# Gate stage of a fused attention and FFN kernel: the clip of x on GpSimd, five products of a pair of groups there, and x rounded earlier in odd groups

## The chip, the cores and the metric

The kernel runs on one core of a Trainium2 chip. The metric is the device time of one execution in microseconds (us); the median of three executions of the kernel before is 351.85 us (351.82 to 353.21). The engines are TensorE (PE; its weight loads are PEld), VectorE (DVE), ScalarE (ACT), GpSimd (POOL) and SyncE (SP).

## The reference, cut to what matters

```python
x = x + xattn(layernorm(x), ctx, Wq, bq, Wk, bk, Wv, bv, Wo, bo)
x = x + ffn(layernorm(x), clip_x, clip_down, w_gate, w_up, w_down)

def ffn(x, clip_x, clip_down, w_gate, w_up, w_down):       # x: 32 x 128 x 256, 704 hidden columns
    def act_q(v, c):
        scale = sigmoid(c) * max(abs(v)) / 127
        return clip(round(v / scale), -128, 127) * scale
    xq = act_q(x, clip_x)
    gate = xq @ weight_q(w_gate).T
    up = xq @ weight_q(w_up).T
    h = act_q(silu(gate) * up, clip_down)
    return h @ weight_q(w_down).T
```

The change lies in the FFN between `xq` and the largest absolute value of `silu(gate) * up`. Both maxima are over the whole tensor, so nothing of `h` can be rounded before all of it is there.

## The kernel before

The attention of the 32 batches fills the first 258 us or so. It leaves the normalised x in SBUF as `Z` (128 tokens of a batch on the partitions, 256 channels in a row). The gate stage (about 264 to 313 us) goes over eight groups g = 0 to 7 of four batches (512 tokens). The down stage after it rounds h and multiplies by `w_down`; the change leaves it alone.

For one group the gate stage does this. ScalarE rounds the group's x to int16 (`round_x`, L869, `xs16`, 128x1024), and VectorE clips it to bf16 (`clip_x`, L1321, `xs`). TensorE turns it with eight transposes (`turn_x`, L651) into a PSUM bank, and VectorE copies that into `xqT` (`copy_xT`, L1335). Rounding and clipping are done for group g + 2 during group g, the transposes and the copy for g + 1. TensorE then makes five chunks of 128 hidden columns, m = 0 to 4: for each two gate matmuls (L662) into one of two banks, and two up matmuls (L668) into one of three banks. The last 64 hidden columns of two groups are done together in odd groups after chunk 0, as the shared chunks (L682, eight pairs of matmuls on half of the columns each).

ScalarE applies SiLU to each gate chunk (`silu`, L875; L891 for the shared one) and writes `Hb`. The product with the up chunk is made on VectorE straight from PSUM (`product`, L1359; `shared_product`, L1366), or, as GpSimd does not read PSUM here, from a copy that ScalarE makes (`upc`, L881) on GpSimd (L1021). `GP` lists the chunks that go to GpSimd: 1, 3 and 4 of each group, and only 1 and 3 of the last. VectorE then takes the largest absolute value of every chunk (`largest`, L1350).

Every engine runs its own list in the order written, with semaphores between them. ScalarE in a group: silu 0, in odd groups the shared silu, silu 1 and copy 1, `round_x(g + 2)`, silu 2, silu 3 and copy 3, silu 4 and copy 4. VectorE in a group: product 0, `largest(g - 1, 3)`, `copy_xT(g + 1)`, in odd groups the shared product, product 2, `clip_x(g + 2)`, `largest(g - 1, 4)`, `largest(g, 0, 3)` over three chunks at once, in odd groups `largest(g, 5)`. GpSimd: products 1, 3, 4, and ahead of product 3 it waits for VectorE's `clip_x(g + 2)`. TensorE: gate and up 0, in odd groups the shared chunks, gate and up 1, `turn_x(g + 1)`, then chunks 2 to 4. The gate matmuls of a chunk wait for the silu two chunks back (its bank), the up matmuls for whoever read the up chunk three back.

Of the kernel before, what the change touches and what calls it, by code (L numbers as in the profile page):

```python
# [18 lines left out]
ALU = mybir.AluOpType  # L19
# [20 lines left out]
NG = B // G  # L40
# [57 lines left out]
def xattn_ffn(nc, x, ctxT, Wq, Wk, Wv, Wo, vectors, w_gate, w_up, w_down, consts, out):  # L98
    with ExitStack() as stack:
# [6 lines left out]
        def sem(name):  # L106
# [58 lines left out]
            "pool_h pool_y "  # L165
# [129 lines left out]
        GP = [(1, 3, 4)] * (NG - 1) + [(1, 3)]  # L295

        def up_read(i):

            g, m = divmod(i, 5)
            if m in GP[g]:  # L300
                return "act_up", 3 * g + GP[g].index(m) + 1
            return "dve_h", 2 * g + m // 2 + 1

        def multiplied(g, m):
            if m in GP[g]:
                return "pool_h", 3 * g + GP[g].index(m) + 1
            return "dve_h", 2 * g + m // 2 + 1
# [90 lines left out]
        def _(eng):  # L398
# [241 lines left out]
            def turn_x(g, tiles=range(G)):  # L640
# [4 lines left out]
                eng.wait_ge(s["dve_xc"], g + 2 if g else 1 + tiles[0] // 2)  # L645
# [83 lines left out]
        def _(eng):  # L729
# [128 lines left out]
            def round_x(g):  # L858
# [8 lines left out]
                elif g < NG:  # L867
                    wait(eng, s["dve_xc"], g if g > 1 else 0)
# [3 lines left out]
            def silu(g, m):  # L872
# [4 lines left out]
                if m in GP[g]:  # L877
                    k = GP[g].index(m)
                    eng.wait_ge(s["pe_up"], 5 * g + m + 1)
                    wait(eng, s["pool_h"], 3 * (g - 1) + k + 1)  # L880
# [6 lines left out]
            for g in range(NG):  # L887
                silu(g, 0)
                if g % 2:
                    eng.wait_ge(s["pe_shared"], g // 2 + 1)  # L890
# [3 lines left out]
                round_x(g + 2)  # L894
# [23 lines left out]
        def _(eng):  # L918
# [94 lines left out]

            for g in range(NG):
                for k, m in enumerate(GP[g]):
                    if m == 3 and g + 2 < NG:

                        eng.wait_ge(s["dve_xc"], g + 4)
                    eng.wait_ge(s["act_silu"], 5 * g + m + 1)
                    eng.wait_ge(s["act_up"], 3 * g + k + 1)  # L1020
                    eng.tensor_tensor(hidden(g, m), hidden(g, m), upc[k][:, :], ALU.mult).then_inc(s["pool_h"], 1)  # L1021
# [7 lines left out]
        def _(eng):  # L1029
# [277 lines left out]
            def clip_x(g):  # L1307

                if g == 0:
                    eng.wait_ge(s["dve_scales"], 1)  # L1310
                    eng.tensor_scalar(xs16[0][:, 2:4, :], Z[:, 2:4, :], small[:, 3:4], None, ALU.mult) \
                       .then_inc(s["dve_xr"], 1)
                    for half in range(2):
                        bs = slice(2 * half, 2 * half + 2)
                        eng.wait_ge(s[("act_xr", "dve_xr")[half]], 1)
                        eng.tensor_scalar(xs[0][:, bs, :], xs16[0][:, bs, :], QMAX, -QMAX - 1,
# [193 lines left out]
```

## Time and profile before

| | us |
|---|---|
| median of three executions | 351.85 |
| profiled execution, its own time | 352.74 |
| its span | 350.8 |
| PE busy | 324.6 (93%) |
| DVE busy | 317.5 (91%) |
| ACT busy | 277.3 (79%) |
| POOL busy | 246.8 (70%) |

The shares are means over stages with different limits, so the gate stage has to be read by itself. In a timeline a row gives the start, then the time (of several instructions in a row from the first start to the last end), the engine, the line and the operation, and in brackets the idle time before it and who ended it. An instruction's duration overlaps its successor's start by about 0.1 us, so the distance between two starts is what one costs a busy engine. Groups of the gate stage can be told by the shared silu (L891), which starts at 270.68, 282.42, 294.15 and 305.50 us, in groups 1, 3, 5 and 7.

### The profile page before, as it was taken

The numbers are of one execution on the slowest core, as the hardware profiler recorded it, in microseconds if no ns is written. First come the engines' busy times: TensorE is split into PE (matmuls) and PEld (weight loads), VectorE is DVE, ScalarE is ACT, GpSimd is POOL, SyncE is SP. The second block draws the span as 40 slices with busy tenths as digits, with TensorE's granted clock in tenths as the row PEclk, the third lists the DMA queues.
The fourth block names the chain that finished last, engine by engine and source line by source line (L and its number), as shares of the span: only waits on it lengthen the run. The fifth ranks groups of instructions, "written<-read, shape, count | busy, mean of one in ns | idle before, by whom it ended". The sixth has DMA issues, their size and how long they took to land.

```text
span 350.8 us, 10842 instructions
## 1 busy us (share of the span) xinstructions
PE 324.6 (93%) x3992; PEld 243.0 (69%) x3999; DVE 317.5 (91%) x633; ACT 277.3 (79%) x525; POOL 246.8 (70%) x419
## 2 busy tenths in 40 slices
PE   7889999999999899999999999999869999987995
PEld 4668787877888678888888888886724443444552
DVE  3789999999999999999899999999977899999997
ACT  3388877898887898888888879886919999929980
POOL 4856688998889799889989899866424575721341
PEclk9999999999999999999999999999989999999999
DMA  6634011110011110011100100000000000000445
GB/s 180 180 111 140 29 34 47 31 29 28 28 36 47 27 31 29 29 34 49 29 28 29 36 17 15 14 13 2 2 0 3 0 3 0 2 0 1 152 149 179
DMA packets 19759, 15.70 MB, mean 45 GB/s; under 512 B 2426, under 2 KB 19452, under 8 KB 19708
## 3 DMA queue, kind: packets, MB, share of 16 engines
q1 hardware_dynamic: 18704, 14.16, 13.3%
q10 hardware_dynamic: 1004, 0.86, 0.9%
q8 instruction: 32, 0.52, 0.6%
q14 instruction: 19, 0.16, 0.1%
HBM read 10.82 MB, written 4.19 MB: 43 GB/s over the span
## 4 chain that ended last, share of the span: by engine, by line
PE 52%; DVE 24%; ACT 10%; issue 9%; DMA 2%; POOL 1%; DVEq 0%; POOLq 0%; ACTq 0%
PE ps_g L530 6%; PE ps_s L501 6%; PE ps_g L550 6%; PE ps_g L450 6%; DVE mx L1037 5%; PE ps_s L483 4%; PE ps_g L434 4%; PE ps_g L436 3%; PE ps_g L461 3%; ACT Hb L875 3%; PE ps_g L462 3%; PE ps_g L402 3%; DMA out<-y 2%; PE ps_g L662 2%; DVE qa L1062 2%
## 5 line engine op out<-in xcount | busy, mean ns | idle before, releaser
L746 ACT ACTIVATE pT<-ps_g 128x512 f32<-128x512 f32 x126 | 65.1, 604 | 22.8 <-PE ps_g L530 22.7
L1037 DVE TENSOR_REDUCE mx<-ps_s 128x16 f32<-128x2048 f32 x32 | 73.3, 2290 | 3.8 <-PE ps_s L501 3.2
L752 ACT ACTIVATE pT<-pT 128x1024 f32<-128x1024 f32 x63 | 67.4, 1070 | 0.0
L1021 POOL TENSOR_TENSOR Hb<-Hb,upc 128x512 f32<-128x512 f32 x23 | 29.0, 1276 | 24.1 <-ACT upc L881 15.3
L938 POOL TENSOR_SCALAR pT<-pT 128x1024 f32<-128x1024 f32 x31 | 32.3, 1041 | 17.6 <-ACT pT L752 16.2
L530 PE MATMUL ps_g<-qa,ka 32*128 32x128 f32 x1024 | 37.5, 282 | 3.1 <-issue 2.3
L530 PEld LDWEIGHTS ps_g<-qa,ka 32*128 32x128 f32 x1024 | 32.2, 186 | 9.0 <-issue 8.9
L501 PE MATMUL ps_s<-km,qT 32*128 32x256 f32 x512 | 34.6, 379 | 3.3 <-ACT xhT L787 2.5
L450 PE MATMUL ps_g<-xhT,wq 128*128 128x128 f32 x256 | 33.9, 275 | 0.6 <-ACT xhT L787 0.6
L550 PE MATMUL ps_g<-pT,vaug 128*32 128x128 f32 x992 | 33.5, 276 | 0.0
L930 POOL TENSOR_TENSOR ka<-km,spare_row 128x512 f32<-128x512 f32 x32 | 33.5, 1046 | 0.0
L483 PE MATMUL ps_s<-wo,attnT 128*128 128x256 f32 x124 | 32.0, 381 | 0.8 <-DVE attnT L1134 0.8
L550 PEld LDWEIGHTS ps_g<-pT,vaug 128*32 128x32 f32 x992 | 25.2, 109 | 10.1 <-ACT pT L746 9.9
L450 PEld LDWEIGHTS ps_g<-xhT,wq 128*128 128x128 f32 x256 | 31.1, 191 | 0.8 <-issue 0.8
L968 POOL TENSOR_TENSOR attn<-o,rc 128x256 f32<-128x256 f32 x31 | 19.6, 631 | 16.4 <-DVE rc L1127 16.4
L781 ACT ACTIVATE km<-ps_g,evenodd 128x256 f32<-128x256 f32 x64 | 26.9, 472 | 3.6 <-PE ps_g L436 3.6
L1062 DVE SCALAR_TENSOR_TENSOR qa<-qT,own_rows,ps_s 128x256 f32<-128x256 f32 x64 | 26.0, 448 | 3.9 <-PE ps_s L512 3.7
L434 PE MATMUL ps_g<-ctx,wk 128*128 128x128 f32 x128 | 28.0, 301 | 0.3 <-ACT pT L746 0.3
L978 POOL TENSOR_TENSOR rstd<-vareps,minus_half 128x1 f32<-128x1 f32 x30 | 28.0, 934 | 0.0
L875 ACT ACTIVATE Hb<-ps_g,gate_scale 128x512 f32<-128x512 f32 x40 | 27.6, 726 | 0.3 <-PE ps_g L662 0.2
L501 PEld LDWEIGHTS ps_s<-km,qT 32*128 32x128 f32 x512 | 24.6, 186 | 4.4 <-issue 3.3
L1026 POOL TENSOR_TENSOR y<-y,X 128x512 f32<-128x512 f32 x7 | 8.9, 1270 | 25.9 <-DVE y L1433 25.9
(179 smaller groups left out, 820.2 us busy)
## 6 DMA issues: line engine op xcount, KB each, us to landing
X<-in_x SPq DMA_DIRECT2D x32, 128.0 KB, 2.3
out<-y SPq DMA_DIRECT2D x15, 256.0 KB, 2.4
ctx<-in_ctxT SPq DMA_DIRECT2D x32, 64.0 KB, 1.8
ctx<-in_ctxT SPq DMA_DIRECT2D x32, 32.0 KB, 2.0
wd_f<-in_w_down SPq DMA_DIRECT2D x1, 704.0 KB, 4.4
wg_f<-in_w_gate SPq DMA_DIRECT2D x1, 640.0 KB, 4.4
wu_f<-in_w_up SPq DMA_DIRECT2D x1, 640.0 KB, 4.5
wq<-in_Wq ACTq DMA_DIRECT2D x1, 256.0 KB, 4.2
```

The source lines that it names most:

```text
L434: eng.matmul(BANK_B[:, c * P:(c + 1) * P], wk[:, 0, c * P:(c + 1) * P], ctx[n.par][:, 0, :], start=True, stop=False)
L450: mm = eng.matmul(BANK_C[:, c * P:(c + 1) * P], wq[:, k, c * P:(c + 1) * P], xhT[:, k, :], start=(k == 0), stop=(k == KC - 1))
L483: mm = eng.matmul(bank[:, 0:C], attnT[:, k, :], wo[:, k, :], start=(k == 0), stop=(k == KC - 1))
L501: mm = eng.matmul(ps_s[:, w, 2 * c * P:2 * (c + 1) * P], qT[b.par][rows, c, :], km[b.par][rows, c, :, :].rearrange("p e t -> p (e t)"), st ...
L530: mm = eng.matmul(bank[:, j * P:(j + 1) * P], ka[b.par][rows, c, e, :], qa[rows, c, e, :], start=True, stop=True)
L550: mm = eng.matmul(strips[32 * j:32 * j + 32, w // 2, w % 2], vaug[m.par][:, head(w, j), :], pT[m.par][:, w, j * P:(j + 1) * P].rearrange(" ...
L746: eng.activation(pT[b.par][:, w, :], STRIPS[w], ACT.Relu, scale=-1.0).then_inc(s["act_neg"], 1)
L752: eng.activation(tiles, tiles, ACT.Exp, scale=-1.0).then_inc(s["act_exp"], 1)
L875: eng.activation(hidden(g, m), ps_gate[i % 2][:, :], ACT.Silu, scale=gate_scale[:, m:m + 1]) \
L930: eng.tensor_tensor(ka[n.par][:, :, :, :], km[n.par][:, :, :, :], row, ALU.add).then_inc(s["pool_ka"], 1)
L1037: eng.tensor_reduce(mx[:, :, :], ps_s[:, :, :].rearrange("p w (j t) -> p w j t", j=4), AX.X, ALU.max).then_inc(s["dve_max"], 1)
L1062: rows = eng.scalar_tensor_tensor(out=qa[:, :, e, :], in0=qT[b.par][:, :, :], scalar=own_rows[:, e:e + 1], in1=shift, op0=ALU.mult, op1=AL ...
```

## The change

- `clip_x` of groups 1 to 7 moves from VectorE to GpSimd, with a semaphore `pool_xc` of its own. GpSimd does it for group g + 2 after product 1 in even groups and ahead of product 1 in odd ones. GpSimd's wait for VectorE's clip goes. Group 0 stays on VectorE (`clip_first_x`).
- GpSimd makes products 1 and 3 of even groups and 1, 3 and 4 of odd ones: five of a pair instead of six, and 20 in all instead of 23. VectorE makes product 4 of even groups, after `largest(g, 0, 3)`. ScalarE's copy 4 of even groups goes; that of group 7 is added.
- In odd groups `round_x(g + 2)` stands on ScalarE before the shared silu instead of after copy 1.
- VectorE takes the maxima of chunks 3 and 4 of an even group in one reduction; in the last group chunks 0 to 2 are taken in one too. There are 24 reductions instead of 30, over the same elements.

```diff
--- before.py
+++ after.py
@@ -162,7 +162,7 @@
             "pool_clip act_exp act_neg act_km act_xt act_v act_q act_misc act_w16 act_wT act_xr act_silu act_silu5 "
             "act_up act_h1 act_xqT "
             "pool_init pool_less1 pool_less2 pool_eps1 pool_rs1 pool_ka xh_done pool_bo pool_attn pool_eps2 pool_rs2 z_done "
-            "pool_h pool_y "
+            "pool_h pool_y pool_xc "
             "pe_small pe_wT pe_xqT pe_gate pe_up pe_shared pe_y").split()}
 
 
@@ -292,19 +292,24 @@
         STRIPS = [bank[:, :] for bank in ps_g]
 
 
-        GP = [(1, 3, 4)] * (NG - 1) + [(1, 3)]
+
+        GP, OWN = ((1, 3), (1, 3, 4)), ((0, 2, 4), (0, 2))
+
+        def gp_count(g):
+
+            return 5 * (g // 2) + (2 if g % 2 else 0)
 
         def up_read(i):
 
             g, m = divmod(i, 5)
-            if m in GP[g]:
-                return "act_up", 3 * g + GP[g].index(m) + 1
-            return "dve_h", 2 * g + m // 2 + 1
+            if m in GP[g % 2]:
+                return "act_up", gp_count(g) + GP[g % 2].index(m) + 1
+            return "dve_h", 5 * g - gp_count(g) + OWN[g % 2].index(m) + 1
 
         def multiplied(g, m):
-            if m in GP[g]:
-                return "pool_h", 3 * g + GP[g].index(m) + 1
-            return "dve_h", 2 * g + m // 2 + 1
+            if m in GP[g % 2]:
+                return "pool_h", gp_count(g) + GP[g % 2].index(m) + 1
+            return "dve_h", 5 * g - gp_count(g) + OWN[g % 2].index(m) + 1
 
         def one(ap):
             return ap.rearrange("p (o t) -> p o t", o=1)
@@ -642,7 +647,10 @@
                 if g == NG:
                     return
                 bank = (ps_o if g or tiles[0] == 0 else BANK_C[:, :]).bitcast(BF16)
-                eng.wait_ge(s["dve_xc"], g + 2 if g else 1 + tiles[0] // 2)
+                if g:
+                    eng.wait_ge(s["pool_xc"], g)
+                else:
+                    eng.wait_ge(s["dve_xc"], 1 + tiles[0] // 2)
                 if g == 1:
                     eng.wait_ge(s["act_xqT"], 1)
                 wait(eng, s["dve_xqT"], g)
@@ -865,7 +873,9 @@
                     eng.copy(xqT[0][:, :, 0:2 * P], ps_o.bitcast(BF16).rearrange("p (k t) -> p k t", k=KC)[:, :, 0:2 * P]) \
                        .then_inc(s["act_xqT"], 1)
                 elif g < NG:
-                    wait(eng, s["dve_xc"], g if g > 1 else 0)
+                    if g == 2:
+                        eng.wait_ge(s["dve_xc"], 2)
+                    wait(eng, s["pool_xc"], g - 2)
                     eng.activation(xs16[g % 2][:, :, :], group(Z, g), ACT.Copy, scale=small[:, 3:4]) \
                        .then_inc(s["act_xr"], 1)
 
@@ -874,10 +884,11 @@
                 eng.wait_ge(s["pe_gate"], 5 * g + m + 1)
                 eng.activation(hidden(g, m), ps_gate[i % 2][:, :], ACT.Silu, scale=gate_scale[:, m:m + 1]) \
                    .then_inc(s["act_silu"], 1)
-                if m in GP[g]:
-                    k = GP[g].index(m)
+                if m in GP[g % 2]:
+                    nth = gp_count(g) + GP[g % 2].index(m)
+                    k = nth % 3
                     eng.wait_ge(s["pe_up"], 5 * g + m + 1)
-                    wait(eng, s["pool_h"], 3 * (g - 1) + k + 1)
+                    wait(eng, s["pool_h"], nth - 2)
                     eng.copy(upc[k][:, :], ps_up[i % 3]).then_inc(s["act_up"], 1)
 
             eng.wait_ge(s["dve_scales"], 1)
@@ -887,11 +898,14 @@
             for g in range(NG):
                 silu(g, 0)
                 if g % 2:
+
+                    round_x(g + 2)
                     eng.wait_ge(s["pe_shared"], g // 2 + 1)
                     eng.activation(hidden(g, 5), ps_t[0][:, :], ACT.Silu, scale=gate_scale[:, 5:6]) \
                        .then_inc(s["act_silu5"], 1)
                 silu(g, 1)
-                round_x(g + 2)
+                if g % 2 == 0:
+                    round_x(g + 2)
                 silu(g, 2)
                 silu(g, 3)
                 silu(g, 4)
@@ -1011,14 +1025,24 @@
                     eng.wait_ge(s["z_done"], m)
                 eng.tensor_tensor(rstd[:, :], vareps[:, :], minus_half[:, :], ALU.pow).then_inc(s["pool_rs2"], 1)
 
+            def clip_x(g):
+
+                if g < NG:
+                    eng.wait_ge(s["act_xr"], g + 1)
+                    wait(eng, s["pe_xqT"], g if g > 1 else 0)
+                    eng.tensor_scalar(xs[g % 2][:, :, :], xs16[g % 2][:, :, :], QMAX, -QMAX - 1,
+                                      ALU.min, ALU.max).then_inc(s["pool_xc"], 1)
+
+            clip_x(1)
             for g in range(NG):
-                for k, m in enumerate(GP[g]):
-                    if m == 3 and g + 2 < NG:
-
-                        eng.wait_ge(s["dve_xc"], g + 4)
+                if g % 2:
+                    clip_x(g + 2)
+                for nth, m in enumerate(GP[g % 2], gp_count(g)):
                     eng.wait_ge(s["act_silu"], 5 * g + m + 1)
-                    eng.wait_ge(s["act_up"], 3 * g + k + 1)
-                    eng.tensor_tensor(hidden(g, m), hidden(g, m), upc[k][:, :], ALU.mult).then_inc(s["pool_h"], 1)
+                    eng.wait_ge(s["act_up"], nth + 1)
+                    eng.tensor_tensor(hidden(g, m), hidden(g, m), upc[nth % 3][:, :], ALU.mult).then_inc(s["pool_h"], 1)
+                    if m == 1 and g % 2 == 0:
+                        clip_x(g + 2)
 
             for g in range(NG - 1):
                 eng.wait_ge(s["dve_y"], 2 * g + 1)
@@ -1304,21 +1328,14 @@
             small_step(eng.tensor_reduce(small[:, 1:2], ps_o[:, 256:256 + P], AX.X, ALU.max))
             small_step(eng.tensor_scalar(small[:, 2:3], small[:, 1:2], sigq[:, 0:1], None, ALU.mult))
             eng.reciprocal(small[:, 3:4], small[:, 2:3]).then_inc(s["dve_scales"], 1)
-            def clip_x(g):
-
-                if g == 0:
-                    eng.wait_ge(s["dve_scales"], 1)
-                    eng.tensor_scalar(xs16[0][:, 2:4, :], Z[:, 2:4, :], small[:, 3:4], None, ALU.mult) \
-                       .then_inc(s["dve_xr"], 1)
-                    for half in range(2):
-                        bs = slice(2 * half, 2 * half + 2)
-                        eng.wait_ge(s[("act_xr", "dve_xr")[half]], 1)
-                        eng.tensor_scalar(xs[0][:, bs, :], xs16[0][:, bs, :], QMAX, -QMAX - 1,
-                                          ALU.min, ALU.max).then_inc(s["dve_xc"], 1)
-                elif g < NG:
-                    eng.wait_ge(s["act_xr"], g + 1)
-                    wait(eng, s["pe_xqT"], g if g > 1 else 0)
-                    eng.tensor_scalar(xs[g % 2][:, :, :], xs16[g % 2][:, :, :], QMAX, -QMAX - 1,
+            def clip_first_x():
+                eng.wait_ge(s["dve_scales"], 1)
+                eng.tensor_scalar(xs16[0][:, 2:4, :], Z[:, 2:4, :], small[:, 3:4], None, ALU.mult) \
+                   .then_inc(s["dve_xr"], 1)
+                for half in range(2):
+                    bs = slice(2 * half, 2 * half + 2)
+                    eng.wait_ge(s[("act_xr", "dve_xr")[half]], 1)
+                    eng.tensor_scalar(xs[0][:, bs, :], xs16[0][:, bs, :], QMAX, -QMAX - 1,
                                       ALU.min, ALU.max).then_inc(s["dve_xc"], 1)
 
             def copy_xT(g):
@@ -1365,38 +1382,37 @@
                     eng.wait_ge(s["pe_shared"], g // 2 + 1)
                     eng.tensor_tensor(hidden(g, 5), ps_t[1][:, :], hidden(g, 5), ALU.mult).then_inc(s["dve_hs"], 1)
 
-            clip_x(0)
+            clip_first_x()
             copy_xT(0)
             eng.tensor_scalar(gate_scale[:, :], wscale[:, 0, :], small[:, 2:3], None, ALU.mult) \
                .then_inc(s["dve_scales"], 1)
             small_step(eng.tensor_scalar(up_scale[:, :], wscale[:, 1, :], small[:, 2:3], None, ALU.mult))
-            clip_x(1)
             for g in range(NG - 1):
                 product(g, 0)
-                largest(g - 1, 3)
+                if g % 2:
+                    largest(g - 1, 3, 2)
+                else:
+                    largest(g - 1, 3)
                 copy_xT(g + 1)
                 shared_product(g)
                 product(g, 2)
-                clip_x(g + 2)
-                largest(g - 1, 4)
-                largest(g, 0, 3)
-                if g % 2:
+                if g % 2 == 0:
+                    largest(g - 1, 4)
+                    largest(g, 0, 3)
+                    product(g, 4)
+                else:
+                    largest(g, 0, 3)
                     largest(g, 5)
             g = NG - 1
             product(g, 0)
-            largest(g - 1, 3)
+            largest(g - 1, 3, 2)
             shared_product(g)
             product(g, 2)
-            largest(g - 1, 4)
-            largest(g, 0)
-            largest(g, 1)
+            largest(g, 0, 3)
             largest(g, 5)
-            product(g, 4)
-            largest(g, 2)
             largest(g, 3)
             largest(g, 4)
-
-            eng.wait_ge(s["dve_hmax"], 3 * NG + 2 + NG // 2)
+            eng.wait_ge(s["dve_hmax"], 2 * NG + 2 * (NG // 2))
             wide = up_scale[:, :].rearrange("p (m o) -> p m o", o=1).broadcast_to([P, M6, NG])
             small_step(eng.tensor_tensor(HMAXS[:, :, :], HMAX[:, :, :], wide, ALU.mult))
             small_step(eng.tensor_reduce(small[:, 0:1], HMAXS[:, :, :].rearrange("p m g -> p (m g)"), AX.X, ALU.max))
```

## Rows read from the trace of the kernel before

**Rows 1.** Windows, groups 3 to 5: window, us, busy (count) of PE, PEld, DVE, ACT, POOL; clock, DMA share, GB/s

```profile
282.42:294.15 11.73, 11.08 (x64) 4.85 (x64) 11.23 (x17) 11.46 (x19) 7.56 (x7) 1.00 0.00 1
```

**Rows 2.** Chain that ended last, in order of time, within the pair of groups 4 and 5

```profile
290.40 0.77 ACT Hb L875
...
291.22 0.60 PE ps_g L662 x2
...
294.15 0.56 ACT Hb L891
```

**Rows 3.** Timeline of ScalarE in group 4 and the start of 5

```profile
288.89 0.66 ACT L881 COPY upc<-ps_s 128x512 f32<-128x512 f32 x1
289.35 1.24 ACT L869 ACTIVATE xs<-Z,small 128x1024 int16<-128x1024 f32 x1
290.40 1.34 ACT L875 ACTIVATE Hb<-ps_g,gate_scale 128x512 f32<-128x512 f32 x2
291.54 0.68 ACT L881 COPY upc<-ps_s 128x512 f32<-128x512 f32 x1
292.01 0.80 ACT L875 ACTIVATE Hb<-ps_g,gate_scale 128x512 f32<-128x512 f32 x1
...
293.05 0.82 ACT L875 ACTIVATE Hb<-ps_g,gate_scale 128x512 f32<-128x512 f32 x1
```

**Rows 4.** Timeline of VectorE in groups 4 and 5

```profile
289.60 0.68 DVE L1359 TENSOR_TENSOR Hb<-ps_s,Hb 128x512 f32<-128x512 f32 x1
...
290.79 0.68 DVE L1335 COPY xqT<-ps_s 128x1024 bf16<-128x1024 bf16 x1
291.39 0.68 DVE L1359 TENSOR_TENSOR Hb<-ps_s,Hb 128x512 f32<-128x512 f32 x1
291.99 0.42 DVE L1321 TENSOR_SCALAR xs<-xs 128x1024 bf16<-128x1024 int16 x1
292.32 2.34 DVE L1350 TENSOR_REDUCE HMAX<-Hb 128x1 f32<-128x512 f32 x2
294.57 0.69 DVE L1359 TENSOR_TENSOR Hb<-ps_s,Hb 128x512 f32<-128x512 f32 x1
...
296.36 0.69 DVE L1366 TENSOR_TENSOR Hb<-ps_g,Hb 128x512 f32<-128x512 f32 x1
297.55 0.69 DVE L1359 TENSOR_TENSOR Hb<-ps_s,Hb 128x512 f32<-128x512 f32 x1 [0.50 <-ACT Hb L875]
```

**Rows 5.** Timeline of GpSimd in group 4

```profile
289.69 1.28 POOL L1021 TENSOR_TENSOR Hb<-Hb,upc 128x512 f32<-128x512 f32 x1 [0.17 <-ACT upc L881]
292.49 2.51 POOL L1021 TENSOR_TENSOR Hb<-Hb,upc 128x512 f32<-128x512 f32 x2 [1.52 <-DVE xs L1321]
```

**Rows 6.** Groups of instructions, whole span: count, busy us, mean ns, idle before by releaser

```profile
L938 POOL TENSOR_SCALAR pT<-pT 128x1024 f32<-128x1024 f32 x31 | 32.3, 1041 | 17.6 <-ACT pT L752 16.2
L1021 POOL TENSOR_TENSOR Hb<-Hb,upc 128x512 f32<-128x512 f32 x23 | 29.0, 1276 | 24.1 <-ACT upc L881 15.3 <-DVE xs L1321 8.8
```

**Rows 7.** Timelines of VectorE and GpSimd in the attention stage, one moment

```profile
208.94 0.68 DVE L1072 TENSOR_SCALAR pT<-pT 128x1024 f32<-128x1024 f32 x1
...
208.43 0.55 POOL L974 TENSOR_TENSOR rstd<-vareps,minus_half 128x1 f32<-128x1 f32 x1
208.94 1.09 POOL L978 TENSOR_TENSOR rstd<-vareps,minus_half 128x1 f32<-128x1 f32 x1
```

**Rows 8.** Timeline of TensorE: the gate matmuls of chunk 3 in group 5

```profile
296.22 0.59 PE L662 MATMUL ps_g<-xqT,wgT 128*128 128x512 bf16 x2
```

**Rows 9.** Timeline of ScalarE: silus 2 and 3 of group 0 and of group 2

```profile
267.01 1.26 ACT L875 ACTIVATE Hb<-ps_g,gate_scale 128x512 f32<-128x512 f32 x2
...
278.67 1.34 ACT L875 ACTIVATE Hb<-ps_g,gate_scale 128x512 f32<-128x512 f32 x2
```

**Rows 10.** Timeline of VectorE: product 0 of group 7, and what follows the stage

```profile
305.97 0.69 DVE L1359 TENSOR_TENSOR Hb<-ps_s,Hb 128x512 f32<-128x512 f32 x1
...
313.34 0.21 DVE L1401 TENSOR_TENSOR HMAXS<-HMAX,up_scale 128x48 f32<-128x48 f32 x1
```

## The prediction, made before the changed kernel ran

> **What bounds the kernel now.** I read the busy shares first, then the windows by stage, then the chain of waits in order of time, and last the timeline of each engine over one pair of groups. The change lies in the gate stage, which works in pairs of an even and an odd group. One pair takes 11.73 us, and in it ACT is busy 11.46, DVE 11.23, PE 11.08 and POOL 7.56 [rows 1]. Three engines are nearly full; POOL has 4 us to spare. What ends last alternates. The chain goes from silu 2 of the even group (290.40) to the gate matmuls of chunk 4 (291.22), through the following matmuls to the shared silu (294.15), and from there along ACT, which is then busy without a gap until the next silu 2 [rows 2, 3]. So the pair is a ring: 3.75 us from silu 2 through PE to the shared silu, and 7.98 us of ACT work after it. ACT's only hole is 293.63 (293.05 plus 0.58) to 294.15, 0.52 us, while PE is at the shared chunks [rows 2, 3]. DVE's only hole is 0.5 to 0.6 us in the odd group, ahead of product 2, which waits for the silu behind `round_x` [rows 4]. After the last group only DVE is left; its list ends at 313.34, and everything after waits for that [rows 10].
>
> **Prices**, as distances between starts. ACT: a silu 0.57 to 0.58, a copy 0.47, a rounding 1.05 [rows 3]. DVE: a product 0.60, the copy of xT 0.60, a clip 0.33, product plus one-chunk reduction 1.19, so the reduction 0.59; the one-chunk and three-chunk reductions together 2.25, so the latter 1.66 and two chunks about 1.13, worked out as 0.59 plus half of 1.07 [rows 4]. POOL: a product 1.28 [rows 6].
>
> **ACT and PE.** (a) One copy less in a pair takes 0.47 off ACT. (b) `round_x` ahead of the shared silu fills the 0.52 hole. Together the ACT part alone would allow 11.73 - 0.52 - 0.47 = 10.74. But the ring now closes elsewhere: from silu 2 of the even group PE has no break. Chunk 3's gate matmuls of the odd group start 5.82 after that silu (290.40 to 296.22) [rows 3, 8], and silu 3 can start 0.62 later (a pair of gate matmuls is out after 0.60 [rows 2]), so at 6.44. Up to there ACT keeps up: silu 0 at 2.28, rounding 2.86 to 3.91, shared silu 3.91 (its matmuls are out at 3.75), silu 1 at 4.49, silu 2 at 5.56. From silu 3 ACT runs on: four more silus and silu 3 itself, that is silus 3, 4, 0, 1 (4 x 0.58), copies 3, 4 and 1 (3 x 0.47) and the even group's rounding (1.05), 4.78 in all. The new ring is 6.44 + 4.78 = 11.2 us, 0.53 less than 11.73. The rounding put ahead delays silu 1 of the odd group; PE's chunk 3 needs its bank at 5.82 and has it at 5.23, so 0.59 of cover is left.
>
> **DVE.** Two clips less (-0.66), one product more (+0.60), one reduction call less (about -0.06): the list of a pair falls from 11.15 to about 11.02, of which the even group has 5.24 (product 0, chunk 3 of g-1, xT, product 2, chunk 4 of g-1, chunks 0 to 2, product 4) and the odd one 5.78. Counted from product 2 of an even group at 0.75, DVE reaches product 2 of the next even group at 11.77; its silu allows 11.95. So DVE waits only 0.2 in a pair and is second in line at once. Product 4, which now sits behind a reduction of 1.66, is done at about 4.3; the up matmuls of the odd chunk 2 want that bank at 5.39. Product 2 of the odd group ends at about 7.9, when the bank is wanted at 7.98: covered, barely.
>
> **POOL.** No row shows a 16-bit clip on POOL. Its price: 1.04 us is a min and max of the same 1024 elements in f32 [rows 6]; below, the 0.42 that DVE takes [rows 4] is an end that no row of POOL speaks for; above, a two-input product costs 1.276 for 512, or 2.5 ns an element, 2.55 for 1024 [rows 6]. I take 1.04, the same operation on the same engine. POOL then works 5 x 1.28 + 2 x 1.04 = 8.5 of 11.2. Even group: product 1 ends at about 0.6, clip 1.6, product 3 from 2.0 (a product starts about 0.8 after its copy does, 288.89 to 289.69 [rows 3, 5]). Odd: the rounding ends at about 4.1, clip to 5.2, products at 5.9, 7.8 and 9.1. Queued behind each clip are the products, and DVE's reductions wait for those: chunk 3 of the even group wanted at 4.8 is there at 3.3, chunk 1 of the odd one wanted at 7.75 is there at 7.15. The transposes want their x at 4.51 and 9.28, against 1.6 and 5.2. The very first clip, ahead of group 0, ends some 0.6 later than on DVE; PE waits at chunk 4 of that group for silu 2 (267.01 [rows 9]) as in every even group, and that hides it. The clip costs nothing up to about 2.2 us. POOL's wait for DVE's clip, 8.8 us in six places [rows 6], goes; nobody waited there.
>
> A DVE instruction of the kind that is moved does disturb POOL: the power of one column takes 0.55, and 1.09 where a `tensor_scalar` of DVE starts with it [rows 7]. After the change no such one is left between POOL's products, and POOL's prices hold. The Trainium skill (SBUF — State Buffer, section SBUF: two separate sides) tells of one pair of ports that the two engines lock by turns for a whole instruction. By that rule the move also takes the last lock out of the stage, which agrees with the sum.
>
> The moved clip costs POOL three times its price on DVE, 1.04 against 0.33 [rows 4, 6]. The Trainium skill (GPSIMD Engine Reference, section Engine selection) speaks against such a move: elementwise work belongs on VectorE. By that rule a pair holds 1.4 us more work in all; it would cost time only if POOL were full, the second and third cases below.
>
> **The sum.** Silu 2 of group 2 starts 11.66 after that of group 0 now [rows 9]; with 0.53 less at 278.14, and that of group 4 at 289.34 (now 290.40). Product 2 of group 4 follows at 290.1 (now 291.39). From there DVE is the chain to the end, without a hole: 3.45 (rest of group 4), 5.78 (5), 5.24 (6), then product 0 of group 7. That puts it at 304.6 (now 305.97). Group 7 now takes 7.37 to 313.34 [rows 10], with eight reductions of one chunk. With product 4 on POOL it will have products 0 and 2 and the shared one (1.80), one reduction of two chunks (1.13), one of three (1.66) and three of one (1.77): 6.36, and 0.1 at its end. POOL is done with the new product 4 at about 309.9, and its reduction starts at 310.4. The list ends at about 311.07 instead of 313.34, 2.27 earlier. For the near miss at 7.98 and the 0.2 between DVE and the ring I take 0.07 off: 2.2 us. PE's stretch of fillers ends earlier by about as much, so what follows moves as a whole. The profiled execution would go from 352.74 to 350.5 (span 348.6); it stood 0.89 above the median, so the median goes from 351.85 to 349.65.
>
> **Rivals.** *POOL's clip is dear, but fits badly* (2.2 to 2.67 us). At 2.55 POOL has 6.4 + 5.1 = 11.5 a pair and is the ring: 0.23 saved in each of three pairs, with part of the last group's gain, about 1.0 us, 350.85. For it: int16 in and bf16 out, of which no POOL row speaks. Against: rows 6 show one-input work at 1.0 ns an element.
>
> *The clip makes POOL the bound and the kernel slower.* This decides from (11.73 - 6.4) / 2 = 2.67 us. If the conversions double the two-input rate (5.1 us), a pair takes 16.6, three pairs lose 14.6, and the time is about 366. Only the missing row speaks for it.
>
> *The ring does not shrink by the full 0.53.* DVE and ring are 0.2 apart, and three banks are handed over with 0.1 to 0.6 of cover. If each miss costs 0.2 to 0.3 a pair, 1.2 to 1.5 us remain: 350.5. For it: DVE's list is full. Against: the timeline before keeps the same prices to 0.02 over whole groups.
>
> *The wait only changes place*: the copy and the hole come back as waits of ACT for PE, and DVE's fewer calls do not count; within 0.5 of before, 351.6.
>
> **How the numbers follow.** I give the forecast 0.62 (own range 349.2 to 350.1), the ring 0.17, the dear clip 0.08, the wait that moves 0.06, the slow POOL 0.07. About 0.5%, 1.76 us, is what a measurement can tell from no change; that is 350.09. Faster 0.63, same 0.29, slower 0.08. The range takes in the forecast, the ring and the dear clip: 349.1 to 351.1. Its low end has DVE's list without its waits in one more pair.
>
> **What the profile would show.** Shared silus 11.2 apart instead of 11.73; POOL's clip at 1.04; no idle of ACT before the shared silu and about 0.3 before silu 3 of odd groups, ended by PE; DVE waiting under 0.3 a pair; its list ending near 311.1; the same 37.5 us after it. A clip above 2.2, DVE waiting for POOL ahead of reductions, or PE waiting for DVE before up matmuls would show it wrong.

## The result and the profile after

Over 22 executions of each on the same chips the median goes from 353.05 to 350.84 us. The ratio is 0.9946, with a 95% interval of 0.9931 to 0.9961: faster by 0.5%. The forecast was 2.2 us less, and between these two medians lie 2.21. It was made from the three executions known then, though, with their median of 351.85. Against that number 350.84 is only 1.0 us less, under half of the forecast, and the named 349.65 was missed by 1.2. Executions of one kernel scatter by 2 us (before: 351.73 to 353.83) and more (after: 349.69 to 353.64), so the traces have to say what the change itself is worth. They say about 1.8 us: the 2.21 between the medians agrees with the forecast by luck.

The page of the changed kernel; its profiled execution took 351.50 us:

```profile
span 349.7 us, 10841 instructions
...
PE 326.1 (93%) x3999; PEld 244.1 (70%) x3999; DVE 314.8 (90%) x623; ACT 276.2 (79%) x522; POOL 250.3 (72%) x423
```

I cut the execution at two instructions. The stage runs from silu 2 of group 0 to the scaling of the maxima (HMAXS). It took 46.33 us before (267.01 [rows 9] to 313.34 [rows 10]) and takes 44.52 after (267.76 to 312.28, shown below), 1.81 less. What follows takes 37.46 and 37.42. What comes ahead of the stage takes 0.75 longer in this profile; 0.60 of that lies in the attention stage, which the change leaves alone, and 0.15 between it and the cut. The last section tells of both. So the spans differ by 1.1 and the stages by 1.8. ScalarE's rows of silus 2 and 3 in group 0 and of silu 2 in group 2:

```profile
267.76 1.26 ACT L885 ACTIVATE Hb<-ps_g,gate_scale 128x512 f32<-128x512 f32 x2
...
278.90 1.31 ACT L885 ACTIVATE Hb<-ps_g,gate_scale 128x512 f32<-128x512 f32 x2
```

The windows view of one pair, from one shared silu to the next, as in [rows 1]:

```profile
282.82:294.00 11.18, 10.79 (x66) 4.92 (x65) 11.05 (x15) 11.00 (x19) 8.40 (x7) 1.00 0.00 1
```

The pair takes 11.18 instead of 11.73 us. ACT is down by 0.46, which is the copy; DVE by 0.18, with two instructions less; POOL is up by 0.84. The chain that ended last, in order of time, over this pair and on to the last row, where it reaches DVE:

```profile
279.69 0.60 PE ps_g L670 x2
...
281.59 0.98 PE ps_g L690 x8
282.57 0.54 PE ps_g L670 x2
...
284.85 0.45 PE ps_g L670 x2
...
285.32 0.02 ACT Hb L885
...
289.19 1.05 ACT xs L879
290.24 0.59 ACT Hb L885
...
296.10 0.66 DVE xqT L1352
```

Before, the chain left PE at the shared chunks for the shared silu [rows 2]. Now it stays on PE through them (L690), through chunks 1 and 2 and up to chunk 3 of the odd group, and passes to ACT at silu 3 (285.32). On ACT's timeline the hole ahead of the shared silu is gone, and a smaller one stands where the forecast put it, ahead of silu 3:

```profile
292.96 1.14 ACT L879 ACTIVATE xs<-Z,small 128x1024 int16<-128x1024 f32 x1
294.00 0.68 ACT L904 ACTIVATE Hb<-ps_g,gate_scale 128x512 f32<-128x512 f32 x1
...
296.50 0.69 ACT L885 ACTIVATE Hb<-ps_g,gate_scale 128x512 f32<-128x512 f32 x1 [0.18 <-PE ps_g L670]
```

From about 296 us the chain is on DVE. Its timeline in groups 4 and 5, then the end of the stage:

```profile
290.31 0.68 DVE L1352 COPY xqT<-ps_s 128x1024 bf16<-128x1024 bf16 x1
290.90 0.68 DVE L1376 TENSOR_TENSOR Hb<-ps_s,Hb 128x512 f32<-128x512 f32 x1
...
297.27 0.68 DVE L1376 TENSOR_TENSOR Hb<-ps_s,Hb 128x512 f32<-128x512 f32 x1
298.08 2.35 DVE L1367 TENSOR_REDUCE HMAX<-Hb 128x3 f32<-128x1536 f32 x2
...
307.91 0.68 DVE L1376 TENSOR_TENSOR Hb<-ps_s,Hb 128x512 f32<-128x512 f32 x1
308.72 3.53 DVE L1367 TENSOR_REDUCE HMAX<-Hb 128x3 f32<-128x1536 f32 x4
312.28 0.21 DVE L1417 TENSOR_TENSOR HMAXS<-HMAX,up_scale 128x48 f32<-128x48 f32 x1
```

Product 2 of group 4 (290.90) follows the copy (290.31) with no wait. From there to HMAXS DVE takes 21.38 us, where the forecast had 20.97 (290.1 to 311.07). The missing 0.4 is in two places: the reduction of chunks 0 to 2 starts 0.81 after product 2 in the odd groups 5 and 7 (297.27 to 298.08, 307.91 to 308.72), and not 0.60.

GpSimd's new clip, from the view of its line (count, shortest, median and longest in ns, first and last start):

```profile
L1033 POOL TENSOR_SCALAR xs<-xs x7: 1039/1039/1040, 265.0 to 294.2; 128x1024 bf16<-128x1024 int16 x7
```

GpSimd's timeline at the start of group 5:

```profile
294.19 1.04 POOL L1033 TENSOR_SCALAR xs<-xs 128x1024 bf16<-128x1024 int16 x1 [0.90 <-ACT xs L879]
295.88 1.27 POOL L1043 TENSOR_TENSOR Hb<-Hb,upc 128x512 f32<-128x512 f32 x1 [0.65 <-ACT upc L892]
```

int16 in and bf16 out costs what f32 did, 1.04 us [rows 6], and nobody but one set of transposes waited for it (0.5 us, in group 0, for the x of group 1). That wait did not reach the path: from the first spread of a maximum to silu 2 of group 0 runs 8 and 9, one with the clip on GpSimd and one without, both take 7.63 us.

### The profile page after: what moved, and what is told of

Same layout as the page of the kernel before. It is cut to its first block, busy times and chain, and to the rows that moved or that the text cites. A ratio compares the mean times of both kernels' runs of the same rounds, so it can differ in the third digit from the quotient of the medians.

```text
span 349.7 us, 10841 instructions
## 1 busy us (share of the span) xinstructions
PE 326.1 (93%) x3999; PEld 244.1 (70%) x3999; DVE 314.8 (90%) x623; ACT 276.2 (79%) x522; POOL 250.3 (72%) x423
## 4 chain that ended last, share of the span: by engine, by line
PE 57%; DVE 23%; issue 10%; ACT 7%; DMA 1%; DVEq 0%; POOL 0%; ACTq 0%; POOLq 0%
PE ps_g L535 6%; PE ps_s L506 6%; PE ps_g L555 6%; PE ps_g L455 6%; DVE mx L1061 5%; PE ps_s L488 4%; PE ps_g L439 4%; PE ps_g L441 3%; PE ps_g L466 3%; PE ps_g L467 3%; PE ps_g L407 3%; PE ps_g L670 2%; PE ps_g L731 2%; DVE qa L1086 2%; ACT Hb L885 2%
## 5 line engine op out<-in xcount | busy, mean ns | idle before, releaser
L1043 POOL TENSOR_TENSOR Hb<-Hb,upc 128x512 f32<-128x512 f32 x20 | 25.3, 1272 | 10.1 <-ACT upc L892 10.1
L1367 DVE TENSOR_REDUCE HMAX<-Hb 128x1 f32<-128x512 f32 (+2 forms) x24 | 26.2, 1123 | 0.7
```

## The experiments

Distances between shared silus are called pairs. The last two columns are the kernel's median, over 22 executions in the first two rows and 4 to 12 in the others, and its ratio to the kernel before, run beside it. Not all rows come from the same chip, and the clock moves the medians, so rows are compared by their stages.

| kernel | pairs | stage | median | ratio (95%) |
|---|---|---|---|---|
| before | 11.74, 11.73, 11.35 | 46.33 | 353.05 | 1 |
| changed | 11.18, 11.18, 10.50 | 44.52 | 350.84 | 0.9946 (0.9931 to 0.9961) |
| 1 shared maximum first | 11.19, 11.19, 10.41 | 44.03 | 350.62 | 0.993 (0.9904 to 0.9956) |
| 2 late rounding | 11.75, 11.74, 11.11 | 45.58 | 352.07 | 0.9969 (0.995 to 0.9989) |
| 3 before, early rounding only | 11.22, 11.33, 10.58 | 45.25 | 351.95 | 0.9962 (0.9942 to 0.9982) |
| 4 six products on GpSimd | 11.22, 11.32, 10.31 | 44.01 | 351.43 | 0.9942 (0.9918 to 0.9966) |
| 5 clip back on VectorE | 11.19, 11.35, 11.23 | 45.45 | 352.05 | 0.9967 (0.9948 to 0.9986) |
| 6 clip twice | 11.19, 11.19, 10.50 | 44.53 | 351.13 | 0.9939 (0.9916 to 0.9963) |
| 7 clip three times | 12.70, 13.13, 12.97 | 50.46 | 357.17 | 1.0113 (1.0079 to 1.0148) |
| 8 changed, more fillers | 11.19, 11.19, 10.50 | 44.53 | 350.54 | 0.9926 (0.9905 to 0.9947) |
| 9 before, more fillers | 11.74, 11.73, 11.34 | 46.31 | 352.31 | 0.998 (0.9971 to 0.999) |
| 10 maxima taken apart | 11.18, 11.19, 10.61 | 44.59 | 351.00 | 0.995 (0.993 to 0.9969) |
| 11 six, shared first, fillers | 11.21, 11.32, 10.29 | 43.90 | 349.79 | 0.9913 (0.9899 to 0.9926) |
| 12 the same, fewer fillers | 11.20, 11.32, 10.30 | 43.91 | 349.23 | 0.9899 (0.9874 to 0.9924) |

**Which part shortens the pairs: runs 2 and 3.** Run 2 takes only the early rounding out of the changed kernel; with it GpSimd's clip of odd groups (the second half of the diff) goes behind product 1.

```diff
-                    round_x(g + 2)
                     eng.wait_ge(s["pe_shared"], g // 2 + 1)
...
                 silu(g, 1)
-                if g % 2 == 0:
-                    round_x(g + 2)
+                round_x(g + 2)
...
-                if g % 2:
-                    clip_x(g + 2)
...
-                    if m == 1 and g % 2 == 0:
+                    if m == 1:
                         clip_x(g + 2)
```

> The changed kernel with the rounding of x back after copy 1 in odd groups (and GpSimd's clip after product 1 there, so that it does not block that product). Theory of the ring: the copy taken out of the even group lies beside TensorE's stretch from silu 2 to the shared chunks, so without the early rounding a pair still takes 11.7 us and ScalarE has its hole of 0.5 (or 0.9 with the copy's place) ahead of the shared silu; stage 45.4 to 45.7. Rival, the sum of ScalarE's work: 0.47 less work a pair gives 11.26, stage 44.5 to 44.7, and the early rounding is worth nothing by itself.

The pairs are back at 11.75 and 11.74, and the stage at 45.58. ScalarE's timeline has its hole again, and a larger one:

```profile
292.30 1.41 ACT L885 ACTIVATE Hb<-ps_g,gate_scale 128x512 f32<-128x512 f32 x2
294.44 0.69 ACT L902 ACTIVATE Hb<-ps_g,gate_scale 128x512 f32<-128x512 f32 x1 [0.73 <-PE ps_g L690]
```

The 0.47 us of the copy that left the even group did not shorten the pair at all; it became idle time. The sum of ScalarE's work, the rival, falls. The 0.75 us that run 2 still gains lie behind the second pair: the third takes 11.11 instead of 11.35, and from the last shared silu to HMAXS 7.32 instead of 7.84.

Run 3 goes the other way: the kernel before, with the rounding moved and nothing else.

```diff
                 if g % 2:
+                    round_x(g + 2)
                     eng.wait_ge(s["pe_shared"], g // 2 + 1)
...
                 silu(g, 1)
-                round_x(g + 2)
+                if g % 2 == 0:
+                    round_x(g + 2)
```

> The kernel before with one edit: in odd groups the rounding of x stands ahead of the shared silu. Clip on VectorE, six products a pair on GpSimd. Theory of the ring: a pair takes 11.2 to 11.3 us, VectorE's hole ahead of product 2 of odd groups goes, and the stage takes 44.5 to 44.8, nearly all of the change's gain. Rival: VectorE's list (11.15 with its two clips) or GpSimd's wait for its clip holds the pair, and the early rounding alone gives under 0.5 us, stage above 45.8.

The first two pairs came out at 11.22 and 11.33, where 11.2 to 11.3 was expected, with the clip on VectorE and six products on GpSimd. The stage of 45.25 missed its 44.5 to 44.8, and is below the 45.8 of the rival. From silu 2 of group 0 to the first shared silu it takes 4.28 us where the kernel before takes 3.67, as the rounding made in group 1 now stands in between, and I had left that out; after the last shared silu it takes 7.84, as before, since DVE's list there is the old one. Moving one line is worth 1.08 of the 1.81 us, and the rest of the change, run 2, 0.75.

**Where DVE's list counts: runs 5, 1 and 10.** Run 5 puts the clip of groups 1 to 7 back on VectorE, after product 2, and GpSimd's wait for it ahead of product 3. The first added line is VectorE's, the rest GpSimd's; the clip's definition, its other calls and the other engines' waits for it are left out here.

```diff
                 product(g, 2)
+                clip_x(g + 2)
...
-                    if m == 1 and g % 2 == 0:
-                        clip_x(g + 2)
+                    if m == 3 and g + 2 < NG:
+                        eng.wait_ge(s["dve_xc"], g + 4)
```

> The changed kernel with one part undone: the clip of groups 1 to 7 is on VectorE again, after product 2, and GpSimd waits for it ahead of product 3. Theory: VectorE's list is what ends the stage, and six clips of 0.33 come back into it (1.98), while the clip now fills the wait of 0.21 between product 2 and the reduction in four groups (-0.84) and a hole of 0.22 goes: stage 45.4 us against 44.52. Rival: the ring of ScalarE and TensorE is the bound and VectorE has room, so the clip's place costs nothing, 44.4 to 44.7.

45.45 us against 45.4. The first pair stays at 11.19, the ring; the second and third grow to 11.35 and 11.23 as DVE falls behind. So the clip on GpSimd is worth 0.9 us, late in the stage. (This overlaps with the 1.08 of the early rounding: DVE's list counts only once the ring is short.)

Run 1 tests the 0.21 us between product 2 and the reduction that reads it.

```diff
                 else:
-                    largest(g, 0, 3)
                     largest(g, 5)
+                    largest(g, 0, 3)
```

(in group 7 as well)

> Stage length here and below: from the start of silu 2 of group 0 to the start of the scaling of the maxima (HMAXS): 46.33 us in the kernel before, 44.52 in the changed one. In the changed kernel the reduction of chunks 0 to 2 starts 0.81 us after product 2 in groups 1, 3, 5 and 7 (0.60 is the price of a product), because it waits for that product to be written. Theory: this 0.21 is what the forecast missed; with the reduction of the shared chunk put between the two, the distance is 0.60 again in all four groups and the stage takes 44.0 to 44.15. Rival: the 0.21 is a wait for GpSimd's product 1 or contention with it; then the gap only moves and the stage stays at 44.4 to 44.6.

DVE's timeline in group 5 of run 1:

```profile
297.26 0.68 DVE L1376 TENSOR_TENSOR Hb<-ps_s,Hb 128x512 f32<-128x512 f32 x1
297.86 2.33 DVE L1367 TENSOR_REDUCE HMAX<-Hb 128x1 f32<-128x512 f32 x2
```

0.60 again, and the stage is 44.03. Run 5 agrees from its side: there the clip stood in between. Run 1 alone would also cover a short wait for GpSimd's product 1, which the reduction reads as well. The changed kernel's trace rules that out: in group 5 this product ends at 297.15 (295.88 plus 1.27, above), before product 2 begins (297.27). So it is the wait for the engine's own product, and not GpSimd.

Run 10 takes the joined reductions apart, six calls more (the second part of the diff is group 7).

```diff
-                    largest(g - 1, 3, 2)
+                    largest(g - 1, 3)
+                    largest(g - 1, 4)
...
-            largest(g, 0, 3)
+            largest(g, 0)
+            largest(g, 1)
+            largest(g, 2)
```

> The changed kernel with its joined reductions taken apart: chunks 3 and 4 of even groups by themselves in odd groups, and in the last group chunks 0 to 2 one by one, six calls more over the same elements. Theory: a call costs 0.055 us of VectorE, and from group 4 on, where VectorE's list ends the stage, four calls lie (one in group 5, three in group 7); in the last group the wait for product 2 shows only before chunk 2, so chunks 0 and 1 cover its 0.21. Stage 44.4 to 44.6. Rival: the saved calls carry a part of the gain, stage 44.8 or more.

44.59, inside its range and 0.07 from the changed kernel, but two effects nearly cancel in this. DVE's timeline in group 7 of run 10:

```profile
306.45 0.68 DVE L1376 TENSOR_TENSOR Hb<-ps_s,Hb 128x512 f32<-128x512 f32 x1
307.05 3.64 DVE L1367 TENSOR_REDUCE HMAX<-Hb 128x1 f32<-128x512 f32 x6
```

From product 2 of group 4 to HMAXS DVE takes 21.39 us, where the changed kernel takes 21.38. The four more calls in it cost 0.05 to 0.06 each, but the first reduction of group 7 starts 0.60 after product 2 and not 0.81, since it reads chunk 0. So in the last group, joining chunks 0 to 2 brought in a wait of 0.21 that is larger than the two calls it saved.

**How much cover GpSimd's clip has: runs 6 and 7.** The clip of groups 2 to 7 is made two or three times, the others into tiles that nobody reads. The waits that keep these tiles in order are left out here.

```diff
+                    for extra in (more if g > 1 else ()):
+                        eng.tensor_scalar(extra[:, :, :], xs16[g % 2][:, :, :], QMAX, -QMAX - 1,
+                                          ALU.min, ALU.max).then_inc(s["pool_more"], 1)
                     eng.tensor_scalar(xs[g % 2][:, :, :], xs16[g % 2][:, :, :], QMAX, -QMAX - 1,
                                       ALU.min, ALU.max).then_inc(s["pool_xc"], 1)
```

> The changed kernel, but GpSimd clips x of groups 2 to 7 twice (the second time into a spare tile that nobody reads), 2.08 us for 1.04. Theory, the forecast's own bound: hidden up to 2.2 us, so the pairs stay at 11.2 and the stage at 44.4 to 44.8. Rival: the clip stands ahead of products for which VectorE waits, its cover is already used up at 1.04, and each us more shows in every odd group: stage 46 to 47.5.

> As the run before with three clips, 3.12 us for each of groups 2 to 7. Theory: GpSimd's list is then 5 x 1.28 + 2 x 3.12 = 12.6 us a pair and takes over as the bound: pairs of 12.6, stage 47.3 to 48.3. Rival: GpSimd's time is still hidden, 44.8; or it was the bound already and the step from two to three is as large as from one to two.

At two clips the pairs and the stage are those of the changed kernel to 0.01. At three the pair is 13.1, and GpSimd has no idle time in it:

```profile
280.83 2.16 POOL L1037 TENSOR_SCALAR more<-xs 128x1024 bf16<-128x1024 int16 x2
283.07 1.04 POOL L1039 TENSOR_SCALAR xs<-xs 128x1024 bf16<-128x1024 int16 x1
284.19 1.27 POOL L1049 TENSOR_TENSOR Hb<-Hb,upc 128x512 f32<-128x512 f32 x1
285.55 2.16 POOL L1037 TENSOR_SCALAR more<-xs 128x1024 bf16<-128x1024 int16 x2
287.79 1.04 POOL L1039 TENSOR_SCALAR xs<-xs 128x1024 bf16<-128x1024 int16 x1
288.91 4.96 POOL L1049 TENSOR_TENSOR Hb<-Hb,upc 128x512 f32<-128x512 f32 x4
293.95 2.16 POOL L1037 TENSOR_SCALAR more<-xs 128x1024 bf16<-128x1024 int16 x2
```

The turning point lies between 2.1 and 3.1 us of clip, where the forecast's 2.67 lies too; no run shows it closer. The loss comes from the named mechanism. Its size was expected too small (47.3 to 48.3, measured 50.46): I had added busy times, while a clip costs 1.12 from start to start (283.07 to 284.19), so a pair 6 x 1.12 + 6.4 = 13.1, and all three pairs pay: 38.80 us together instead of 32.86, which is the whole 5.94 by which the stage is longer.

**TensorE's clock and the scatter: runs 8 and 9.** A spread hands a maximum to all 128 partitions by a small matmul; the first stands ahead of the gate stage, the second behind it. The same fillers, matmuls whose result nobody reads, are added to either kernel: 10 ahead of the first spread, 5 ahead of the second, 7 behind it.

```diff
-            keep_busy_between(BANK_A, wg_q, 8)
+            keep_busy_between(BANK_A, wg_q, 18)
...
-            keep_busy_between(BANK_C, wgT, 5)
+            keep_busy_between(BANK_C, wgT, 10)
             spread_max(eng, 2)
-            keep_busy_between(BANK_C, wgT, 6)
+            keep_busy_between(BANK_C, wgT, 13)
```

> The changed kernel with more of the matmuls that only keep TensorE busy: 10 more ahead of the first spread of a maximum, 5 ahead of the second and 7 behind it. In the profiles so far TensorE's granted clock halves after TensorE's idle stretches of 2.8 us (before the gate stage) and of 1.4 and 1.9 us (before the down stage), for a stretch that differs from execution to execution: 3.4 us before the gate stage in the kernel before, 6.4 in one run, none in another; 2 to 6 us in the down stage in some. Theory: this is what scatters the times and hid half of the gain in the first medians; with the idle filled, the clock stays at 1.00 over 256 to 268 and 312 to 325, the stage stays at 44.5, and the median falls 0.5 to 1.2 us below the changed kernel's. Rival: the scatter comes from elsewhere (DMA, the attention stage) and the median stays within 0.3 of the changed kernel's.

> The kernel before with the same additional fillers as in the run of the changed kernel with more fillers. Theory: with TensorE's clock held at 1.00 the two kernels differ by their stages alone, 46.33 against 44.53, 1.8 us: since that run gave 350.54, this one gives 352.1 to 352.6, with its executions within 1.2 us of each other. Rival: the slow stretches take part in the gain itself (the changed kernel falls into them more or less often by its own doing), and the difference at full clock is under 1.3 or over 2.3 us.

The windows view (the third number from the end is the granted clock) of the changed kernel, then of run 8:

```profile
258.00:262.00 4.00, 2.31 (x7) 1.08 (x8) 2.79 (x9) 0.72 (x1) 0.00 (x0) 0.74 0.00 0
318.00:320.00 2.00, 2.00 (x10) 0.79 (x7) 1.88 (x5) 2.00 (x4) 0.00 (x0) 0.50 0.00 0
```

```profile
258.00:262.00 4.00, 2.92 (x14) 1.12 (x12) 2.88 (x9) 0.72 (x1) 0.00 (x0) 1.00 0.00 0
316.00:320.00 4.00, 3.91 (x28) 2.35 (x29) 3.74 (x11) 4.00 (x8) 0.00 (x0) 1.00 0.00 0
```

0.50 is the lower of TensorE's two levels, 1.2 GHz. With the fillers it is gone in both places, and the executions lie within 0.7 us of each other (350.08 to 350.80) and within 0.9 for run 9 (351.74 to 352.61). The two medians differ by 1.77 us, though they were taken on different chips; the two stages by 46.31 - 44.53 = 1.78. That is the change's worth without the clock. Run 8's median is only 0.3 below the changed kernel's, where 0.5 to 1.2 was expected; 0.3 was the rival's figure. The scatter shrank, but the changed kernel's eight fastest executions (349.69 to 350.13, mean clock 0.993 to 0.998) take no longer than run 8's. Whether the fillers themselves cost something is open.

**A faster version: runs 4, 11 and 12.** Run 4 gives GpSimd product 4 of even groups too.

```diff
-        GP, OWN = ((1, 3), (1, 3, 4)), ((0, 2, 4), (0, 2))
+        GP, OWN = ((1, 3, 4), (1, 3, 4)), ((0, 2), (0, 2))
...
-            return 5 * (g // 2) + (2 if g % 2 else 0)
+            return 3 * g
...
                     largest(g, 0, 3)
-                    product(g, 4)
```

> The changed kernel, but GpSimd keeps product 4 in even groups too (six a pair, 24 in all), with ScalarE's copy; VectorE has 16. Theory: GpSimd works 6 x 1.28 + 2 x 1.04 = 9.8 of 11.3 us, the ring stays at 11.2 to 11.3, VectorE's list falls to 10.6 a pair, and from product 2 of group 4 it is some 0.6 to 1.1 us shorter; stage 43.5 to 43.9. Rival: GpSimd's products then come too late for VectorE's reductions and the stage stays at 44.4 or more, with VectorE waiting for GpSimd.

44.01, 0.5 less than the changed kernel and 0.1 above the range; both theories have a part, since DVE now waits for GpSimd ahead of the joined reduction, 0.25 in group 5:

```profile
293.10 1.22 DVE L1367 TENSOR_REDUCE HMAX<-Hb 128x2 f32<-128x1024 f32 x1 [0.25 <-POOL Hb L1043]
```

Its median of 351.43 is no better than the changed kernel's for all that: 9 of its 12 executions have a mean clock below 0.993. Run 11 adds run 1's order and run 8's fillers.

> The changed kernel with three edits together: product 4 of even groups on GpSimd as well (six a pair), the shared chunk's reduction ahead of that of chunks 0 to 2, and more fillers. Theory: from the stage of 44.01 with six products 0.2 goes in each of groups 5 and 7: 43.5 to 43.7, the clock stays at 1.00, and the median is 1.0 to 1.5 us below that of the changed kernel with more fillers (350.54), so 349.0 to 349.6. Rival: GpSimd's products come too late and hold the reductions, stage above 43.9.

The stage takes 43.90, above the 43.5 to 43.7, because GpSimd's products come late for the reduction even so: the 0.2 gained behind product 2 of group 5 comes back ahead of the joined reduction of group 7, which starts 0.84 after product 0 instead of 0.62 in run 4. DVE's timeline in group 7 of run 11:

```profile
303.73 1.22 DVE L1367 TENSOR_REDUCE HMAX<-Hb 128x2 f32<-128x1024 f32 x1 [0.17 <-POOL Hb L1043]
...
311.50 0.29 DVE L1420 TENSOR_REDUCE small<-ps_s 128x1 f32<-128x128 f32 x1 [0.95 <-PE ps_s L328]
```

The second row is what run 12 mends (`keep_busy_between(BANK_C, wgT, 10)` to 7).

> The run before (six products, shared reduction first, more fillers) with 7 fillers instead of 10 ahead of the second spread of a maximum. In that run VectorE waited 0.95 us for the spread instead of 0.58, since the fillers ran past the moment at which VectorE was ready, and the stretch after the stage took 37.82 instead of 37.45. Theory: with 7 the wait is 0.58 again, the stretch 37.4 to 37.5, the stage stays at 43.9, and the median falls by 0.3 to 0.4 to about 349.4. Rival: the 0.37 is not the fillers' doing and stays.

The stretch after the stage goes from 37.82 to 37.46 us, and the median, on another chip, to 349.23, 1.0% below the kernel before and the best of all.

## Why the prediction was right or wrong

- The ring of ACT and PE: right. 11.20 was forecast, 11.18 measured, 11.13 forecast for the first (silu 2 of group 0 to that of group 2, 267.76 to 278.90: 11.14). Runs 2 and 3 show that the early rounding does nearly all of this alone (11.22 and 11.33).
- ACT's part allowing 10.74, but not getting it: right. (The prediction speaks of five silus and lists four; its sum of 4.78 has the four, and 285.32 to 290.09 is 4.77.) The hole of 0.52 went and one of 0.3 came ahead of silu 3 (295.64 to 296.50 is 0.86, a silu is 0.57).
- GpSimd's clip at 1.04, hidden up to 2.2, slower from 2.67: right in price. Runs 6 and 7 agree with the bounds without locating them, and by them the two rivals of a dear clip were false for want of a dear clip, not of a mechanism.
- DVE's list: a step that failed. The forecast priced product 2 to the reduction behind it at 0.60, as in [rows 4], where a clip or another reduction always stood between. The change takes both away in odd groups, and the reduction, which reads what that product writes, starts 0.21 later: 0.42 on the path in groups 5 and 7. With it DVE's list of a pair is 11.23 and not 11.02, DVE, not the ring, is the slower of the two by a hair, and its 0.2 of waiting is gone. 2.27 less 0.42 is 1.85; the stage gave 1.81.
- "What follows moves as a whole": right for the length, 37.46 and 37.42 in the two profiles.
- The base, the other step that failed: the forecast carried 2.2 us over to the median of three executions, 351.85. These stood 1.2 us below the median of 22. Of the 30 executions of the kernel before that ran beside runs 1 to 4, the 8 with a mean granted clock of 1.00 took 351.53 to 352.35, the 22 others 352.51 to 354.47 (later ones are split less cleanly: one at 0.995 took 351.58). The forecast took the offset of the profiled execution (0.89) over as it stood. Of it, 0.73 is the slow stretch of clock: from the first spread to silu 2 of group 0 this execution takes 8.36 us, and runs 8 and 9 at full clock 7.63. The level of 349.65 is only approached by the changed kernel's fastest executions (349.69 and 349.71).
- The two misses are apart in kind: the first is 0.4 us of the change's own worth, the second 1.2 us of the level that it was counted from. That the medians of 22 differ by 2.21 all the same is luck, as the stages differ by 1.81.
- The rival of a ring that does not shrink by all of 0.53 was false for the ring; what it named as its support, DVE's full list, is where the loss was. The wait that only changes place is what happens without the early rounding (run 2).
- The clip on GpSimd instead of VectorE makes the stage 0.9 us shorter (run 5), as GpSimd has idle time and VectorE, from product 2 of group 4 on, has next to none. The Trainium skill (GPSIMD Engine Reference, section Engine selection) advises to keep elementwise work on VectorE. The prices agree with it, 1.04 us on GpSimd against 0.33 on VectorE; for the stage the measurement decides against it here, and in run 7, with GpSimd full, more of such work there does cost time.

## What to carry to other kernels

When several engines are nearly full, find the ring that sets the pace and ask on which side of it the work lies: 0.47 us taken from ScalarE beside TensorE's stretch gave nothing, and a move without any saving gave 1.1. When an edit takes out the instructions between a producer and its reader on one engine, price the distance anew, since what stood between was hiding the wait. And before comparing levels of time, read the granted clock of each execution.

## What the runs showed of the hardware

TensorE's clock falls to its lower level in some executions and not in others at the same place in the same code. Ahead of the gate stage TensorE idles for 2.8 us; about when that idle ends the clock fell to 0.50 and stayed there for about 3.4 us in the profiles of both kernels, for about 6.8 in that of run 3, and not at all in that of run 4. From the first spread to silu 2 of group 0 this makes 8.36 us (before), 8.51 (changed), 9.48 (run 3) and 7.63 (run 4, and runs 8 and 9 with the fillers). Where the down stage begins, after idles of 1.37 and 1.86 us, the changed kernel's profile has 0.50 at 318 to 320; the kernel before has 1.00 there after idles of 1.46 and 1.86. In run 1's profile the low stretch held on for 6 us and the part after the stage took 38.78 instead of 37.4:

```profile
318.00:324.00 6.00, 6.00 (x25) 2.76 (x24) 5.28 (x10) 6.00 (x11) 1.27 (x1) 0.50 0.13 42
```

A mean clock below 0.993, which takes more than one stretch of 3.4 us, came in 14 of 22 executions of the changed kernel and in 18 of 76 of the one before. So the changed kernel may fall into a second or a longer stretch more often and give back some of its gain; why it would is open. The 0.6 us by which the attention stage ends later in one profile than in another (first spread at 258.24 to 259.39 us, in kernels whose code up to there is the same but for fillers) was not traced either.

GpSimd's products kept 1.26 to 1.29 us and its clip 1.04 beside VectorE's products and reductions in every run, and a clip there costs 0.08 us more from start to start than it is busy (1.12 for 1.04, run 7). A reduction call costs 0.05 to 0.06 us beyond its elements, and a reduction that reads what the product just ahead of it on DVE writes starts 0.21 us later than one that does not.
